# Attention scores as two products of stacked bf16 parts in a gated cross-attention and ternary feed-forward block

**Profiler page.** The page is one execution under the profiler, slowest core; times in us unless marked ns, Lnnn a source line. Parts: engine busy times, 40 slices in busy tenths (PEclk is TensorE's granted clock), DMA queues, the critical chain, the costliest instruction groups (busy, mean ns, idle before and its releaser), DMA issues.

```text
span 1639.6 us, 44338 instructions
## 1 busy us (share of the span) xinstructions
PE 1537.8 (94%) x14542; PEld 1260.9 (77%) x14542; DVE 1418.8 (87%) x3098; ACT 1236.8 (75%) x3017; POOL 1160.2 (71%) x1881
## 2 busy tenths in 40 slices
PE   3599999999999999999999999999999999999985
PEld 2578888788788878878888887888888788788863
DVE  5179998989999999998999999899999989989985
ACT  2287877887787878778787877877877887787862
POOL 6567777777777777777777777777777777777732
PEclk9799999999999999999999999999999999999997
DMA  3324444443443444445344444545445443443412
GB/s 118 110 85 126 124 120 123 116 138 110 118 133 111 130 116 133 117 117 133 107 130 120 118 132 114 131 112 126 124 112 134 116 138 108 121 129 111 124 51 42
DMA packets 251762, 191.78 MB, mean 117 GB/s; under 512 B 149776, under 2 KB 202128, under 8 KB 251536
## 3 DMA queue, kind: packets, MB, share of 16 engines
q1 hardware_dynamic: 250256, 188.81, 41.7%
q10 hardware_dynamic: 1280, 0.14, 0.1%
HBM read 37.88 MB, written 16.78 MB: 33 GB/s over the span
## 4 chain that ended last, share of the span: by engine, by line
PE 74%; DVE 14%; issue 4%; POOL 1%; ACT 1%; DMA 0%; POOLq 0%; DVEq 0%; ACTq 0%
PE psum L589 11%; PE psum L617 11%; PE psum L527 10%; PE psum L537 8%; PE psum L560 5%; PE psum L517 5%; PE psum L602 5%; PE psum L544 5%; PE psum L576 4%; DVE row_max L840 4%; PE psum L510 4%; PE psum L628 3%; DVE h L868 3%; DVE gu L864 3%; DVE st L929 2%
## 5 line engine op out<-in xcount | busy, mean ns | idle before, releaser
L726 ACT ACTIVATE prob_t<-psum 128x1024 f32<-128x1024 f32 x256 | 262.3, 1025 | 96.6 <-PE psum L527 96.6
L840 DVE TENSOR_REDUCE row_max<-psum 128x8 f32<-128x1024 f32 x256 | 311.8, 1218 | 21.9 <-PE psum L517 21.1
L719 ACT ACTIVATE s_low<-psum,row_max 128x128 f32<-128x128 f32 x1024 | 279.0, 392 | 1.5 <-DVE row_max L840 1.4
L527 PE MATMUL psum<-ident,s_low 128*128 128x128 f32 x2048 | 268.0, 274 | 7.8 <-ACT s_low L719 5.5
L734 ACT ACTIVATE th<-psum,sm 128x512 f32<-128x512 f32 x256 | 176.0, 688 | 98.6 <-PE psum L617 98.6
L527 PEld LDWEIGHTS psum<-ident,s_low 128*128 128x128 f32 x2048 | 228.3, 141 | 15.3 <-ACT s_low L719 6.1
L517 PE MATMUL psum<-k_stk,q_stk 128*128 128x256 f32 x1024 | 196.8, 314 | 0.0
L868 DVE TENSOR_TENSOR h<-gu,psum 128x512 f32<-128x512 f32 x256 | 175.9, 687 | 8.8
L864 DVE SCALAR_TENSOR_TENSOR gu<-th,psum 128x512 f32<-128x512 f32 x256 | 174.8, 683 | 6.7 <-ACT th L734 6.4
L617 PE MATMUL psum<-wg_t,xq_t 128*128 128x512 f16 x512 | 154.6, 384 | 12.9 <-DVE h L868 12.1
L517 PEld LDWEIGHTS psum<-k_stk,q_stk 128*128 128x128 f32 x1024 | 151.0, 190 | 16.7 <-issue 0.2
(11 more groups left out here) (120 smaller groups left out, 3509.5 us busy)
## 6 DMA issues: line engine op xcount, KB each, us to landing
k_stk<-k_t SPq DMA_DIRECT2D x384, 128.0 KB, 2.3
q_stk<-q_t SPq DMA_DIRECT2D x192, 256.0 KB, 2.8
c_in<-in_ctx SPq DMA_DIRECT2D x64, 256.0 KB
x_in<-in_x SPq DMA_DIRECT2D x64, 256.0 KB
out<-y SPq DMA_DIRECT2D x128, 128.0 KB
h_t<-hq SPq DMA_TRANSPOSE x128, 3.2
g_nat<-in_L_ffn_w_gate SPq DMA_DIRECT2D x1, 1024.0 KB, 8.0
g_nat<-in_L_ffn_w_up SPq DMA_DIRECT2D x1, 1024.0 KB, 10.4
```

Of the source, the lines that this page charges most:

```text
L527: last = nc.tensor.transpose(S_B[half][:, n * P:(n + 1) * P], s_low[:, HPC * half + n, :], ident[:, :])
L719: last = nc.scalar.activation(s_low[:, HPC + n, :], S_B[1][:, n * P:(n + 1) * P], ACT.Identity, bias=row_max[:, HPC + n:HPC + n + 1])
L726: nc.scalar.activation(prob_t[:, HPC * half:HPC * (half + 1), :].rearrange("p h k -> p (h k)"), S_B[half], ACT.Exp).then_inc(p_ok[half], 1)
L840: nc.vector.tensor_reduce(out=row_max[:, HPC * half:HPC * (half + 1)], in_=S_B[half].rearrange("p (h k) -> p h k", k=P), axis=AX.X, op=ALU ...
```

**Timings so far.**

| what | value |
|---|---|
| device time, median of 3 runs | 1643.72 us (1641.79 to 1643.86) |
| span of the profiled execution | 1639.6 us |
| PE busy | 1537.8 us (94%) |
| DVE busy | 1418.8 us (87%) |
| ACT busy | 1236.8 us (75%) |
| POOL busy | 1160.2 us (71%) |
| DMA, main queue | 188.81 MB, 41.7% of 16 engines |
| chain that ended last | PE 74%, DVE 14%, issue 4% |

**Reference program.**

```python
def mha(querys, keys, values, ...):          # causal, 16 heads of 16
    q, k, v = querys @ Wq.T + bq, keys @ Wk.T + bk, values @ Wv.T + bv
    scores = einsum('bhqd,bhkd->bhqk', q, k) / sqrt(16)
    scores = where(tril, scores, -inf)
    return (softmax(scores) @ v) @ Wo.T + bo

def bitlinear(x, w):                         # rows of x rounded to 8 bits, w to -1, 0, 1
    return act_quant(x) @ weight_quant(w).T

x = x + tanh(g_xattn) * mha(layernorm(x), ctx, ctx)
n = layernorm(x)
x = x + tanh(g_ffn) * bitlinear(silu(bitlinear(n, w_gate)) * bitlinear(n, w_up), w_down)
```

**Patch.**

- q and k are projected in another order of columns and each split into three bf16 parts: ScalarE casts the first and the second, GpSimd takes the two differences.
- A first product with the queries on partitions (`rough`) stacks three of the products of parts and serves the row maxima alone. GpSimd splits the negated maxima in two bf16 parts, TensorE transposes them in one product, ScalarE copies them to `m_rows` and issues the transfer into two rows per head of `q_all`.
- A second product with the keys on partitions (`scores`) stacks six of the products of parts, with rows for part of the mask and for the maxima; the exponential is taken from it directly. The subtraction into `s_low` and the 16 transposes a tile are gone.
- The product per pair of heads becomes one per head, of 128 columns, in both. Both halves of the heads now take turns in one pair of banks for `rough` and one for `scores`. `rough` runs one tile ahead of `scores`.
- Mask products: per half two of 4 x 48 columns ahead of `rough` and two of 4 x 98 ahead of `scores`; before, two of 4 x 96.
- Stacking transfers per pair: six of 128 KB for k and three of 256 KB for q before; three for k and three for q (`rough`) and six for k and six for q (`scores`), 128 KB each, after. In the setup, GpSimd's fills of the stacked buffers are replaced by 30 transfers.
- The gate and up products are issued apart, and the order of the work is written anew on every engine, over a pair of tiles. VectorE's and GpSimd's longer helpers are cut into shorter ones for this; what they compute stays. The order of TensorE is shown, those of the others are left out.

```diff
-Q_STACK, K_STACK = (HI, LO, HI), (HI, HI, LO)
+Q_STACK, K_STACK = (0, 1, 0, 1, 2, 0), (0, 0, 1, 1, 0, 2)
+ROUGH = 3
...
-    PAIR_HD = 2 * HD
-    STEP = P // PAIR_HD
-    FREE = 3
+    STEP = P // HD
+    FULL = len(Q_STACK)
     RING = 4
-    HB = HEADS // (2 * DC)
+    KEYS_IN_ROWS = (STEP - ROUGH) * HD
+    MAX_ROWS = 2
+    QUERIES_IN_ROWS = (STEP - FULL) * HD - MAX_ROWS
+    FIRST_QUERY = P - 1 - QUERIES_IN_ROWS
+    MASK_COLS = FIRST_QUERY + FIRST_QUERY % 2
...
-        q_t = sb("q_t", [P, 2, DC, 2, P], F32R)
-        k_t = sb("k_t", [P, 2, DC, 2, P], F32R)
-        q_stk = [sb(f"q_stk{n}", [P, HB, DC, 2, P], F32R) for n in range(2)]
-        k_stk = [sb(f"k_stk{n}", [P, 2, HB, DC, 2, P], F32R) for n in range(2)]
+        q_t = sb("q_t", [P, 3, DC, 2, P], BF16)
+        k_t = sb("k_t", [P, 3, DC, 2, P], BF16)
+        q_all = [sb(f"q_all{n}", [P, HPC, DC, 2, P], BF16) for n in range(2)]
+        k_all = [sb(f"k_all{n}", [P, HPC, DC, 2, P], BF16) for n in range(2)]
+        q_rough = [sb(f"q_rough{n}", [P, HPC, DC, 2, P], BF16) for n in range(2)]
+        k_rough = [sb(f"k_rough{n}", [P, HPC, DC, 2, P], BF16) for n in range(2)]
+        mx = sb("mx", [P, MAX_ROWS, HPC, DC], BF16)
+        m_rows = sb("m_rows", [MAX_ROWS * HEADS, P], BF16)
...
+                def fill(dst, src):
+                    heads = HPC * DC * 2
+                    sp.dma_start(dst.rearrange("r x c s t -> r (x c s) t"),
+                                 src.unsqueeze(1).to_broadcast((src.shape[0], heads, P))).then_inc(rows_in, 16)
+
+                sp.wait_ge(masks, 3)
+                few = QUERIES_IN_ROWS - HD
+                for n in range(2):
+                    for r in range(ROUGH, STEP):
+                        at = (r - ROUGH) * HD
+                        fill(k_rough[n][r:P:STEP], ident_b[at:at + HD, :])
+                        fill(q_rough[n][r:P:STEP], causal_t[at:at + HD, :])
+                    for dst, src in ((k_all[n], causal), (q_all[n], ident_b)):
+                        fill(dst[FULL:P:STEP], src[FIRST_QUERY:FIRST_QUERY + HD, :])
+                        fill(dst[FULL + 1:STEP * few:STEP], src[FIRST_QUERY + HD:P - 1, :])
+                    fill(k_all[n][STEP * few + FULL + 1:P:STEP], ones_b[0:MAX_ROWS, :])
+                sp.wait_ge(rows_in, 2 * (2 * (STEP - ROUGH) + 5) * 16)
+
...
-        S_B = [bank(0, 2), bank(2, 2)]
+        ROUGH_S, S_T = bank(0, 2), bank(2, 2)
+        MAX_T = bank(0).bitcast(BF16)[0:MAX_ROWS * HEADS, 0:P]
...
+                def stack(dst, src, part, n, done):
+                    sp.dma_start(dst[n:P:STEP].rearrange("d x c s t -> d x (c s t)"),
+                                 src[:, part].rearrange("p c s t -> p (c s t)")).then_inc(done, 16)
+
                 def spread_k(c):
                     p = c.spread
-                    sp.wait_ge(k_hi, 2 * p + 2)
-                    sp.wait_ge(k_lo, 2 * p + 2)
+                    sp.wait_ge(k_p2, 2 * p + 2)
+                    wait(sp, r_mm[1], 2 * p - 2)
+                    for n, part in enumerate(K_STACK[:ROUGH]):
+                        stack(k_rough[p % 2], k_t, part, n, k_rough_ld)
+
+                def spread_k_all(c):
+                    p = c.spread
+                    sp.wait_ge(k_p3, 2 * p + 2)
                     wait(sp, s_mm[1], 2 * p - 2)
                     for n, part in enumerate(K_STACK):
-                        for a in range(2):
-                            rows = slice(64 * a + n, 64 * a + 64, STEP)
-                            sp.dma_start(k_stk[p % 2][rows, a].rearrange("e h c s k -> e h (c s k)").bitcast(F32),
-                                         k_t[64 * a:64 * a + 64, part].rearrange("p c s k -> p (c s k)").bitcast(F32)
-                                         ).then_inc(k_ld, 16)
+                        stack(k_all[p % 2], k_t, part, n, k_all_ld)
 
                 def spread_q(c):
                     p = c.spread
-                    sp.wait_ge(q_hi, 2 * p + 2)
-                    sp.wait_ge(q_lo, 2 * p + 2)
+                    sp.wait_ge(q_p2, 2 * p + 2)
+                    wait(sp, r_mm[1], 2 * p - 2)
+                    for n, part in enumerate(Q_STACK[:ROUGH]):
+                        stack(q_rough[p % 2], q_t, part, n, q_rough_ld)
+
+                def spread_q_all(c):
+                    p = c.spread
+                    sp.wait_ge(q_p3, 2 * p + 2)
                     wait(sp, s_mm[1], 2 * p - 2)
                     for n, part in enumerate(Q_STACK):
-                        sp.dma_start(q_stk[p % 2][n:P:STEP].rearrange("e h c s q -> e h (c s q)").bitcast(F32),
-                                     q_t[:, part].rearrange("p c s q -> p (c s q)").bitcast(F32)).then_inc(q_ld, 16)
+                        stack(q_all[p % 2], q_t, part, n, q_all_ld)
 
...
-                def scores(t, half):
+                def rough(c, half):
+                    t = c.t + 1
                     p, s = t // 2, t % 2
-                    wait(pe, p_ok[half], t)
+                    if half == 0:
+                        wait(pe, m_cp, t)
+                    else:
+                        pe.wait_ge(s_max[0], t + 1)
                     for b in range(2):
-                        late = S_B[half][:, b * BANK:(b + 1) * BANK].rearrange("p (h k) -> p h k", k=P)[:, :, PAIR_HD:P]
+                        late = ROUGH_S[:, b * BANK:(b + 1) * BANK].rearrange("p (h k) -> p h k", k=P)[:, :, KEYS_IN_ROWS:P]
                         nc.tensor.matmul(late, ident_b[:, :],
-                                         causal[:, PAIR_HD:P].unsqueeze(1).to_broadcast((P, 4, P - PAIR_HD)),
+                                         causal[:, KEYS_IN_ROWS:P].unsqueeze(1).to_broadcast((P, 4, P - KEYS_IN_ROWS)),
                                          start=True, stop=False, skip_group_check=True)
-                    pe.wait_ge(k_ld, 6 * 16 * (p + 1))
-                    pe.wait_ge(q_ld, 3 * 16 * (p + 1))
-                    for g in range(4):
-                        h, c = (4 * half + g) // DC, g % DC
-                        last = nc.tensor.matmul(S_B[half][:, 2 * g * P:(2 * g + 2) * P], q_stk[p % 2][:, h, c, s, :],
-                                                k_stk[p % 2][:, :, h, c, s, :],
-                                                start=False, stop=g % 2 == 1, skip_group_check=True)
+                    pe.wait_ge(k_rough_ld, ROUGH * 16 * (p + 1))
+                    pe.wait_ge(q_rough_ld, ROUGH * 16 * (p + 1))
+                    for n in range(HPC):
+                        last = nc.tensor.matmul(ROUGH_S[:, n * P:(n + 1) * P], q_rough[p % 2][:, n, half, s, :],
+                                                k_rough[p % 2][:, n, half, s, :],
+                                                start=False, stop=n % 4 == 3, skip_group_check=True)
+                    last.then_inc(r_mm[half], 1)
+
+                def max_t(c):
+                    pe.wait_ge(mx_ok, c.t + 2)
+                    nc.tensor.transpose(MAX_T, mx[:, :, :, :].rearrange("p n x c -> p (n x c)"), ident_b[:, :]).then_inc(mx_tr, 1)
+
+                def scores(c, half):
+                    p, s = c.t // 2, c.s
+                    wait(pe, p_ok[1 - half], c.t + half)
+                    for b in range(2):
+                        early = S_T[:, b * BANK:(b + 1) * BANK].rearrange("p (h q) -> p h q", q=P)[:, :, 0:MASK_COLS]
+                        nc.tensor.matmul(early, causal[:, :],
+                                         ident_b[:, 0:MASK_COLS].unsqueeze(1).to_broadcast((P, 4, MASK_COLS)),
+                                         start=True, stop=False, skip_group_check=True)
+                    pe.wait_ge(k_all_ld, FULL * 16 * (p + 1))
+                    pe.wait_ge(q_all_ld, FULL * 16 * (p + 1))
+                    pe.wait_ge(m_ld, 16 * c.tile(0))
+                    for n in range(HPC):
+                        last = nc.tensor.matmul(S_T[:, n * P:(n + 1) * P], k_all[p % 2][:, n, half, s, :],
+                                                q_all[p % 2][:, n, half, s, :],
+                                                start=False, stop=n % 4 == 3, skip_group_check=True)
                     last.then_inc(s_mm[half], 1)
-
-                def shifted_t(c, half):
-                    pe.wait_ge(s_sub[half], c.tile(0))
-                    if half == 0:
-                        pe.wait_ge(s_sub_act, c.tile(0))
-                    for n in range(HPC):
-                        last = nc.tensor.transpose(S_B[half][:, n * P:(n + 1) * P], s_low[:, HPC * half + n, :], ident[:, :])
-                    last.then_inc(p_tr[half], 1)
 
...
+                def body(i):
+                    even_after = Section(i + 1, 0)
+                    even = Section(i, 0)
+                    odd = Section(i, 1)
+                    if even.projects:
+                        inputs_t(even)
+                    if even.ahead:
+                        rough(even, 1)
+                    if even.down:
+                        down(even)
```

(238 more changed lines are left out.)

494 lines of the change are left out of this document (215 added, 279 removed).

**Predicted.** The prediction took TensorE to bound the kernel: 4.60 us a tile removed, 3.8 added, 0.8 saved, 102 us over 128 tiles, with 5 us charged for transfers and chains. It predicted 1540 us, range 1465 to 1630 us.

**Outcome.** The kernel now needs 3.3% less time.

The changed kernel takes 1587.99 us (median of 4 runs, 1584.86 to 1590.28) against 1643.7 us; the ratio is 0.9667, with a 95% interval of 0.9651 to 0.9682. That is 55.7 us less.

The account below looks back on a forecast made before the run.

Parts of the forecast that it names:

- The direction: Whole kernel: predicted faster, 1540 us; chance of faster by over 0.2% 0.82, slower by over 0.2% 0.15.
- TensorE bounds the kernel: Middle stretch, where the change acts: TensorE busy 392.61 of 400 us at full granted clock, VectorE only 362.95.
- The sum of the work removed and added: TensorE's score work per tile: 4.60 us removed, 3.8 us added, 0.8 us saved; 102 us over 128 tiles.
- The bf16 products at 65 to 98 ns: 32 new 128-column products a tile: 65 ns with weight loads hidden, 98 if loads pace; 70 ns taken, 2.2 us.
- slower case: Weight loads pace the 32 products, 3.1 us, and chains idle TensorE 0.4 us more a tile: about 1695 us; slower 0.15.
- The other engines leave room: VectorE loses 0.67 us a tile from about 10.8, floor near 10.1; ScalarE loses shifts, 2.1 us a tile, for casts.
- The transfers and the longer chains at 5 us: Stacking transfers rise from nine to eighteen a pair, maxima pass several engines; running a tile ahead, charged 5 us.

**Why the forecast had the right direction and a saving twice too large.**

**What caused the gain.** The changed kernel runs at 11.51 us a tile instead of 12.00, 62.8 us over 128 tiles; a setup 10.6 us longer takes part of it back, and the measured difference is 55.7 us. Two things stand behind the shorter period: TensorE's score work fell from 3.45 to 3.03 us a tile, and the new orders of work took away waits of TensorE. The shorter work does not do it alone: the kernel before with 4 of its 16 transposes left out, 0.44 us a tile less for TensorE, took 1628.51 us, 13.7 us less; with less subtraction on VectorE and ScalarE besides, 1627.44 us. Under the old orders TensorE waited in every tile for ScalarE's copy of the attention output (0.20 us), and once a pair of tiles for VectorE's gating, the end of a 3.9 us run of VectorE's work (0.33 us), and for GpSimd's splitting of the input of q (0.36 us). With the 4 transposes left out the last two waits grew by 0.46 us a pair, half of what TensorE had been spared. In the changed kernel none of the three holds TensorE any longer.

So about 14 us of the 63 came with the size of the score work under the old orders, and the rest only with the new orders beside it. The new orders with the old score work were not tried, so what they bring alone is open. It need not be little: the trace shows 0.19 us a tile of idle time before, 24 us in all, but it leaves out what ends within the drain of the product before, as most of the 0.20 us at the attention output does; the three waits together are 0.55 us a tile. About 0.3 us of that came back in other products, as TensorE's work outside the scores takes 8.33 us a tile instead of 8.36 with these hidden waits included; why was not tried.

**The direction was in part luck.** The prediction gave the new orders no term. By the run with 4 transposes left out, 0.44 us a tile of shorter work under the old orders is worth 13.7 us, and the longer setup costs 10.6; as an estimate, some 3 us would have been left.

**TensorE bounds the kernel: nearly right.** It was 98% busy between 800 and 1200 us, and still not the only bound. With 0.88 us a tile of transposes more, the kernel before slowed by 0.65 us a tile; with 0.32 us of mask products more, the changed kernel slowed by 0.22 us. Taking all mask products out of the changed kernel shortened TensorE's score work by 0.82 us and the period by 0.25 us a tile (1559.75 us). Here a share of 98% told that more work costs time, and did not tell that less work gives it back.

**The sum of the work removed and added: the step that failed.** The forecast added up TensorE's score work: 4.60 us a tile removed, 3.8 us added, 0.8 us saved and 102 us in all. Taken from start to start it was 3.45 removed, 3.03 added and 0.42 saved; both terms were too large, by 1.15 and 0.8 us, and most of the two errors cancelled. The 4.60 us came from the busy time of groups, which holds the drain of the last product of each batch, while the next batch already streams; between 100 and 1500 us the groups of the kernel before sum to 1725 us, where TensorE was busy 1371 us. The new masks were sized by such busy times as well, at 0.64 ns a column, 1.49 us. With the masks of the first product issued twice, the 768 further columns took 0.32 us, 0.42 ns a column; all the masks of the changed kernel took 1.03 us.

**The bf16 products at 65 to 98 ns: too dear.** The forecast took 70 ns for each of the 32 and named a slower case in which their weight loads set the pace. They took 57 to 58 ns each, at a granted clock of 1.00, although the record of each one's weight load is 97 to 98 ns long, so the loads were hidden throughout, and the rival in which they pace the products did not come true. The Trainium skill, in "TensorE: Matmul & The Clock Gate", section "Wait — 56ns, not 53.3ns?", gives 55.6 ns from start to start for 128 columns at the full clock; the trace is about 2 ns above it.

**The other engines leave room: right in amount, wrong in effect.** The forecast took VectorE and ScalarE to be relieved and out of the way. VectorE's busy time fell by 116 us and ScalarE's by 229 us, and GpSimd's rose by 78 us. Relief of the first two was worth nothing under the old orders, and relief of GpSimd nothing in the changed kernel without its mask products (1564.2 us, against 1559.75 us without that relief).

**The transfers and the longer chains at 5 us: too little, by TensorE's waits.** Between 100 and 1500 us TensorE stood idle 10.6 us for the transpose of the hidden rows and 5.0 us for the stacking of q, and before the change for neither. The number of transfers is not what matters: with a third of the stacking transfers left out these waits were still 14.5 us, and the kernel took 1581.65 us, about 5 us less than the changed one, of which the loop's earlier start is 2.7. The forecast of 1540 us also leaves the 5 us out: 102 us less is 1541 us, and with the charge the sum is 1546. The chain of waits of the changed kernel runs through transfers now, most of all the transpose of the hidden rows (start, us, what):

```profile
1013.65 1.13 POOL hq L1173
1014.79 0.02 issue
1014.80 4.49 DMA h_t<-hq
1019.30 0.14 issue
1019.43 1.03 PE psum L692 x8
```

That one took 4.49 us, beside a median landing of 3.3 us in the changed kernel and 3.2 before. In the loop it is TensorE's largest wait, 18.6 us over the whole run against 7.8 us before.

**Left out of the sum: the setup.** The 30 transfers that fill the constant rows of the stacked buffers occupy SyncE's queue until 48.86 us, and the loop begins at 51.57 instead of 41.02 us. Without 28 of them, and with GpSimd's zeroing of the buffers short enough not to hold VectorE, the loop began at 39.63 us and the kernel took 1571.77 us, about 15 us less than the changed one, with some 5 us either way.

What stays open is which limit stands next to TensorE in the changed kernel. It is neither GpSimd's load nor, alone, the number of stacking transfers; with the masks out the waits point to the hidden rows' transpose and to ScalarE's copies in the new order, and no run took these away.

**What to carry to other kernels.**

Price work on a pipelined engine from start to start in the timeline, not from a group's busy time, above all when many short batches are exchanged for others. Before booking a saving on an engine that is almost always busy, look for its starts that stand a fixed time behind the end of another engine's work: here such waits were three times the idle time shown, and shorter work alone turned into longer waits. A one-time cost in the setup belongs in the sum as well; here it took a sixth of the loop's gain.

**What the runs showed of the hardware.**

A VectorE copy of 128x256 f32 from SBUF to SBUF took 0.30 us in the kernel before and 11.44 us when GpSimd was in a row of eight long memsets; it ended at 32.06 us, as the last long memset ended at 31.91 us, while VectorE's maxima over one SBUF tile and its operations on PSUM kept their times beside them (2.28 and 1.28 us). The Trainium skill, in "SBUF — State Buffer", section "🔬 SBUF: two separate sides", says that the two engines share a pair of ports under an exclusive lock, held for a whole instruction; the trace agrees that the copy was held, and it was held through four memsets in a row, not one. With the eight memsets done before it began, the copy took 0.28 us.

A memset of 128x4096 bf16 took 3.51 us on GpSimd and the same bytes as 128x2048 f32 took 1.81 us: these two are paid by the element, not by the byte.
